# An attention and FFN kernel: x in four transfers, an earlier third context, layer-norm statistics in four groups, and two FFN tiles started ahead of the last output projection

## The edit

The transfer of x rows 4 to 15 (1536 KB) becomes two: sequences 4 and 5 at the same place, sequences 6 to 15 after the key pieces of pair 1. The context of pair 2 is issued right behind the query pieces of pair 0, where it had stood at the head of pair 1's transfers, behind the FFN weights, three constant tables and the values of pair 0. The values of pair 0 go ahead of the tables of slot 1, and the key table of slot 2 moves behind x. VectorE takes the statistics of sequences 4 and 5 where it had taken those of 4 to 15; those of 6 and 7 move into half-stage (2, 1), those of 8 to 15 into (3, 0) and (3, 1). At the end, TensorE runs `up` of tiles 1 and 2 and `turn` of tile 0 ahead of the output projection of sequence 15, and ScalarE and VectorE have the matching steps in the matching places.

```diff
--- before.py
+++ after.py
...
@@ -371,7 +371,7 @@
 
             def first_pair():
                 load_ctx(1)
-                sp.dma_start(x_all[:, 4:NB, :], x_d[4:NB].rearrange("b t d -> t b d")).then_inc(x_rest, 16)
+                sp.dma_start(x_all[:, 4:6, :], x_d[4:6].rearrange("b t d -> t b d")).then_inc(x_third, 16)
                 key_pieces(0)
                 sp.wait_ge(q_high, 1)
                 query_pieces(0, [r for r in range(NCOMB) if Q_PART[r] == 0])
@@ -379,21 +379,21 @@
                 query_pieces(0, [r for r in range(NCOMB) if Q_PART[r] == 1])
                 sp.wait_ge(q_parts, 1)
                 query_pieces(0, [r for r in range(NCOMB) if Q_PART[r] == 2])
+                load_ctx(2)
                 store_v(0)
                 sp.dma_start(w1_raw.rearrange("p (a d) -> p a d", a=8), w1_d.rearrange("(a p) d -> p a d", p=P)).then_inc(
                     w12_in, 16)
                 sp.dma_start(w2_raw.rearrange("p (a f) -> p a f", a=2), w2_d.rearrange("(a p) f -> p a f", p=P)).then_inc(
                     w12_in, 16)
+                load_v(0)
                 query_table(1)
                 key_table(1)
-                key_table(2)
-                load_v(0)
 
             def body(J):
                 if J == 0:
                     first_pair()
                 elif J < NPAIR:
-                    if J + 1 < NPAIR:
+                    if 1 < J < NPAIR - 1:
                         load_ctx(J + 1)
                     if J == 2:
 
@@ -407,6 +407,9 @@
                     query_pieces(J, range(NCOMB))
                     store_v(J)
                     key_pieces(J)
+                    if J == 1:
+                        sp.dma_start(x_all[:, 6:NB, :], x_d[6:NB].rearrange("b t d -> t b d")).then_inc(x_rest, 16)
+                        key_table(2)
                     load_v(J)
                 if J == 1:
                     wo_v = wo_d.rearrange("(x c g d) n -> x g d c n", x=HK, c=2, g=2)
@@ -601,8 +604,6 @@
                                 if grp == 6 and has_v:
                                     project_out(pv)
                                 scores_t(grp, t)
-                        if k == 7 and has_v and not has_t:
-                            project_out(pv)
                         if at == (NPAIR, 1) and k == 9:
                             transpose_xq(0)
                         if at == (NPAIR + 1, 0) and k == 9:
@@ -610,10 +611,12 @@
                         if at == (NPAIR + 1, 1) and k == 9:
                             step(0)
                         if at == (NPAIR + 2, 0) and k == 4:
+                            up(1, 1)
+                            up(2, 0)
                             transpose_xq(2)
-                            step(1)
                         if at == (NPAIR + 2, 0) and k == 9:
-                            step(2)
+                            turn(0, 0)
+                            project_out(pv)
                         if at == (2, 0) and k == 3:
 
                             pe.wait_ge(w_sq, 2)
@@ -784,7 +787,7 @@
                 def normalise(J, b):
 
                     n = 2 * J + b
-                    wait(act, ln1_factor, min(J, 2))
+                    wait(act, ln1_factor, min(J, 4))
                     wait(act, act_t_done, 2 * J)
                     nc.scalar.activation(xn[:, b, :], x_all[:, n, :], ACT.Identity, bias=nmr1[:, n:n + 1],
                                          scale=rstd1[:, n:n + 1]).then_inc(xn_ready, 1)
@@ -839,9 +842,10 @@
                     if at == (NPAIR + 1, 1):
                         step(0)
                     if at == (NPAIR + 2, 0):
+                        gelu(1, 1)
+                        gelu(2, 0)
                         xq_t_from_bank(2)
-                        step(1)
-                        step(2)
+                        transposed_out(0, 0)
 
             def round_weights(m):
 
@@ -964,7 +968,11 @@
                         ins = nc.gpsimd.tensor_tensor(low[:, src], k_rest[:, src], mid[:, src], ALU.subtract)
                     ins.then_inc(k_low, 1)
                 if J == 0:
-                    ln1_factors(4, NB, 4, 2)
+                    ln1_factors(4, 6, 4, 2)
+                if J == 2:
+                    ln1_factors(6, 8, 6, 3)
+                if J == 3:
+                    ln1_factors(8, NB, 8, 4)
                 if J == 1:
                     pool.wait_ge(w_ms, 1)
                     nc.gpsimd.tensor_tensor(small[:, 4:6], small[:, 2:4], neg_half[:, 0:2], ALU.pow).then_inc(w_rms, 1)
@@ -1022,7 +1030,7 @@
             run(body)
             for n in range(NB):
                 round_h(n)
-                if n == 1:
+                if n == 2:
                     ln2_factors(12, NB, 3)
                 if 2 <= n < 6:
                     normalise_x1(3, n - 2, n - 1)
@@ -1037,8 +1045,8 @@
             nc.vector.memset(k_split[:], 0.0).then_inc(nm_step, 1)
 
             def ln1_stats_of(n):
-                nc.vector.bn_stats(stats[:], x_all[:, n, :]).then_inc(nm_step, 1)
-                dve.wait_ge(nm_step, 2 + n)
+                nc.vector.bn_stats(stats[:], x_all[:, n, :]).then_inc(ln1_step, 1)
+                dve.wait_ge(ln1_step, n + 1)
                 nc.vector.bn_aggr(mv1[:, n, :], stats[:]).then_inc(ln1_stats, 1)
                 dve.wait_ge(ln1_stats, n + 1)
 
@@ -1050,6 +1058,7 @@
                 e = quad % 2
                 nc.vector.memset(rows_of[32 * quad:32 * quad + 32, 1 + quad // 2, e:e + 1], 1.0).then_inc(rows_step, 1)
             dve.wait_ge(rows_step, 7)
+            dve.wait_ge(nm_step, 1)
             dve.wait_ge(x_first, 16)
             for n in range(2):
                 ln1_stats_of(n)
@@ -1180,7 +1189,7 @@
                 nc.vector.tensor_copy(rows[:, :, TAIL:LEFT[0]], rows[:, :, 2 * UNIT + BLK // 2:3 * UNIT])
                 nc.vector.tensor_copy(rows[:, :, LEFT[0]:LEFT[0] + BLK], rows[:, :, 0:BLK]).then_inc(k_parts, 1)
 
-            NM0 = 1 + NB
+            NM0 = 1
 
             def body(J):
                 for u in range(2):
@@ -1200,6 +1209,8 @@
                             maximum(hk, s)
                         if hk == 3 and has_v:
                             turn_values(s - 2)
+                        if hk == 3 and at == (NPAIR + 2, 0):
+                            step(0)
                         if hk == 4 and has_v:
                             divide(s - 2)
                         if hk == 5 and has_v:
@@ -1208,6 +1219,11 @@
                             rest_of_k(J)
                         if hk == 6 and u == 1 and 0 < J < NPAIR:
                             repeat_keys(J)
+                        if hk in (5, 6) and at == (2, 1):
+                            dve.wait_ge(x_rest, 16)
+                            ln1_stats_of(hk + 1)
+                        if hk in (1, 3, 5, 7) and at in ((3, 0), (3, 1)):
+                            ln1_stats_of(8 + 4 * at[1] + hk // 2)
                         if hk == 2 and at == (2, 0):
                             weight_scales()
                         if hk in (4, 5, 6, 7) and at == (2, 0):
@@ -1228,6 +1244,8 @@
                             step(1)
                     if has_s:
                         split_maxima(s, 4 * s + NM0)
+                    if at == (NPAIR + 2, 0):
+                        step(2)
                     if has_v:
                         residual(s - 2)
                     if u == 0 and has_a:
@@ -1235,14 +1253,11 @@
                         if J == 0:
                             first_parts_of_q()
                     if at == (0, 1):
-                        dve.wait_ge(x_rest, 16)
-                        for n in range(4, NB):
+                        dve.wait_ge(x_third, 16)
+                        for n in range(4, 6):
                             ln1_stats_of(n)
-                    if at == (NPAIR + 1, 1):
-                        step(0)
                     if at == (NPAIR + 2, 0):
                         ln2_moments(12, NB)
-                        step(2)
 
             def weight_scales():
 
```

More of the change, by code:

```diff
@@ L208, in xattn_ffn @@
         y_out = k1[:, 4096:5120].bitcast(F32).rearrange("p (s d) -> p s d", s=2)
-        x_first, x_rest, x_second, id_in, wq_in, wkv_in, wo_in, w12_in = (sem(n) for n in (
-            "x_first", "x_rest", "x_second", "id_in", "wq_in", "wkv_in", "wo_in", "w12_in"))
+        x_first, x_rest, x_second, x_third, id_in, wq_in, wkv_in, wo_in, w12_in = (sem(n) for n in (
+            "x_first", "x_rest", "x_second", "x_third", "id_in", "wq_in", "wkv_in", "wo_in", "w12_in"))
         ctx_in_s, v_stored, v_staged, m_moved = map(sem2, ("ctx_loaded", "v_stored", "v_staged", "m_moved"))
@@ L216, in xattn_ffn @@
         tab_in = [sem(f"tab_in_{i}") for i in range(SLOTS)]
-        (wq_ready, wk_ready, ident_ready, const_ready, v_zero, ln1_stats, ln1_rstd, xn_ready,
+        (wq_ready, wk_ready, ident_ready, const_ready, v_zero, ln1_step, ln1_stats, ln1_rstd, xn_ready,
```

(2 more changed lines are left out.)

## The computation

```python
def layer(x, ctx, Wq, Wk, Wv, Wsk, Wsv, Wo, w1, w2):   # x, ctx: 16 x 128 x 256 f32
    hn = layernorm(x)                                  # per row, no affine
    q = heads(concat([ctx, hn]) @ Wq, 32)              # 32 query heads of 8
    keys = concat([rep4(heads(ctx @ Wsk, 8)), rep4(heads(hn @ Wk, 8))])
    vals = concat([rep4(heads(ctx @ Wsv, 8)), rep4(heads(hn @ Wv, 8))])
    scores = q @ keys.T / sqrt(8) + alibi              # causal, window 64 on ctx, 32 on hn
    x = x + (softmax(scores) @ vals).reshape @ Wo
    h = gelu(bitlinear(layernorm(x), w1))              # w1: 1024 x 256, ternary weights
    return x + bitlinear(h, w2)                        # inputs rounded to 8 bit by row
```

## Baseline

| what | value |
|---|---|
| time, median of 3 (range) | 336.75 us (335.32 to 339.6) |
| profiled execution: time, span | 336.32 us, 334.1 us |
| busy: TensorE matmul, VectorE, ScalarE, GpSimd | 260.6, 233.2, 183.8, 127.5 us (78%, 70%, 55%, 38% of the span) |
| DMA | 31.68 MB, mean 95 GB/s; 179 to 301 GB/s in the first seven slices of 8.35 us |
| chain that ended last | PE 42%, DVE 22%, ACT 14%, issue 8%, DMA 8%, SyncE's queue 3% |
| of that chain, transfers of the maxima rows (q_aug<-nm_rows) | 3%; the one issued at 90.17 us took 8.27 us, the one at 267.06 us 2.31 us |
| ScalarE's squares of the FFN weights | begin at 40.78 us, when the second weight transfer has landed |

### Profiler output for the unedited kernel

The page is one execution under the profiler, slowest core; times in us unless marked ns, Lnnn a source line. Parts: engine busy times, 40 slices in busy tenths (PEclk is TensorE's granted clock), DMA queues, the critical chain, the costliest instruction groups (busy, mean ns, idle before and its releaser), DMA issues.

```text
span 334.1 us, 8574 instructions
## 1 busy us (share of the span) xinstructions
PE 260.6 (78%) x3362; PEld 191.9 (57%) x3362; DVE 233.2 (70%) x681; ACT 183.8 (55%) x296; POOL 127.5 (38%) x207
## 2 busy tenths in 40 slices
PE   0775820877979889979979988997887975998995
PEld 0553510655756667657647656765555743675774
DVE  6178840394957686796697778679999756579772
ACT  3150650278828755663764765564543574586872
POOL 8300700484500620350260071049648522585441
PEclk9998755698999999999999999999999599899999
DMA  9996998402854251043044025014100000011111
GB/s 253 213 270 184 301 214 179 120 21 73 198 148 102 64 147 48 25 140 96 3 113 141 4 77 143 9 34 140 54 8 5 3 3 2 0 49 48 48 48 63
DMA packets 25639, 31.68 MB, mean 95 GB/s; under 512 B 3104, under 2 KB 21792, under 8 KB 25120
## 3 DMA queue, kind: packets, MB, share of 16 engines
q1 hardware_dynamic: 24496, 30.16, 33.6%
q10 hardware_dynamic: 1104, 0.98, 1.0%
HBM read 16.79 MB, written 3.15 MB: 60 GB/s over the span
## 4 chain that ended last, share of the span: by engine, by line
PE 42%; DVE 22%; ACT 14%; issue 8%; DMA 8%; SPq 3%; POOL 2%; ACTq 1%; POOLq 0%; DVEq 0%
PE psum L447 6%; PE psum L552 6%; DVE neg_max L1087 5%; ACT probs L771 4%; PE psum L460 4%; PE psum L509 3%; DMA q_aug<-nm_rows 3%; DMA q_aug<-in_L_ffn_w_dram 3%; PE psum L668 3%; PE psum L680 3%; PE psum L690 3%; DVE neg_max L1085 3%; PE psum L436 2%; ACT q_split L732 2%; PE psum L561 2%
## 5 line engine op out<-in xcount | busy, mean ns | idle before, releaser
L771 ACT ACTIVATE probs<-psum 128x512 f32<-128x512 f32 x128 | 71.3, 596 | 54.4 <-PE psum L509 37.0
L1085 DVE TENSOR_REDUCE neg_max<-psum 128x3 f32<-128x192 f32 x128 | 44.3, 346 | 39.2 <-PE psum L485 38.7
L1087 DVE TENSOR_REDUCE neg_max<-psum 128x2 f32<-128x320 f32 x128 | 61.4, 480 | 0.0
L958 POOL TENSOR_TENSOR q_split<-wq_both,q_split 64x1024 bf16<-64x1024 f32 x7 | 14.9, 2125 | 102.0 <-ACT q_split L744 102.0
L509 PE MATMUL psum<-q_aug,k_aug 121*128 121x128 bf16 x384 | 43.0, 228 | 10.6 <-ACT probs L771 5.1
L509 PEld LDWEIGHTS psum<-q_aug,k_aug 121*128 121x128 bf16 x384 | 26.7, 101 | 24.5 <-ACT probs L771 12.2
L447 PE MATMUL psum<-act_t,wq_both 128*128 128x256 f32 x128 | 34.8, 414 | 3.1 <-ACT act_t L725 2.5
L480 PE MATMUL psum<-k_aug,q_aug 118*128 118x64 bf16 x128 | 26.0, 203 | 12.3 <-DVE neg_max L1087 8.1
L485 PE MATMUL psum<-k_aug,q_aug 118*128 118x160 bf16 x128 | 30.7, 242 | 0.0
L483 PE MATMUL psum<-k_aug,q_aug 118*128 118x160 bf16 x128 | 30.7, 242 | 0.0
L447 PEld LDWEIGHTS psum<-act_t,wq_both 128*128 128x128 f32 x128 | 25.0, 207 | 7.7 <-ACT act_t L725 3.9
(11 more groups left out here) (122 smaller groups left out, 580.4 us busy)
## 6 DMA issues: line engine op xcount, KB each, us to landing
q_aug<-q_split SPq DMA_DIRECT2D x48, 128.0 KB
k_aug<-k_split SPq DMA_DIRECT2D x48, 92.0 KB
q_aug<-in_q_const_dram SPq DMA_DIRECT2D x3, 1280.0 KB, 10.2
k_aug<-in_k_const_dram SPq DMA_DIRECT2D x3, 920.0 KB, 18.7
ctx_in<-in_ctx_dram SPq DMA_DIRECT2D x8, 256.0 KB, 4.0
q_aug<-in_L_ffn_w_dram SPq DMA_DIRECT2D x2, 1024.0 KB, 8.9
out_dram<-k_aug SPq DMA_DIRECT2D x16, 128.0 KB, 1.7
x_all<-in_x_dram SPq DMA_DIRECT2D x1, 1536.0 KB, 17.5
```

The lines of the kernel that those rows point to most:

```text
L771: nc.scalar.activation(probs[:, t % 2, grp, :], bank_t[grp % 2], ACT.Exp).then_inc(exp_done, 1)
L1085: nc.vector.tensor_reduce(neg_max[:, 0:3, hk:hk + 1], bank[:, 0:192].rearrange("p (a b) -> p a b", a=3), AX.X, ALU.max, negate=True)
L1087: nc.vector.tensor_reduce(neg_max[:, 3:5, hk:hk + 1], bank[:, 192:512].rearrange("p (a b) -> p a b", a=2), AX.X, ALU.max, negate=True).the ...
```

## On the chip

Change in run time: -3.1%.

The changed kernel takes 327.14 us (median of 4 runs, 325.97 to 329.32) beside 338.18 us for the kernel before on the same chip: a ratio of 0.969, 95% interval 0.960 to 0.978. A second time, on another chip, it took 326.33 us beside 336.34 us: 0.969, interval 0.962 to 0.976. The profiled execution took 326.87 us with a span of 325.0 us, 9.1 us less than before.

What follows compares the result with a forecast made beforehand. The prediction took TensorE's waits at the two ends, before pair 2's transposes and the last output projection, as the cost. Sum: -11.4 + 1.5 - 1 + 2 - 2.5 = -11.4 us, or 325.3 us, range 318 to 331.

Steps and rivals of the forecast that it cites:

- 8.9 us for the start: Start of the kernel: the context's 11.4 us, less 1.5 us given back, plus 1 us from the queue, less 2 us statistics.
- The wait before pair 2, 11.4 us: TensorE's 12.90 us idle before pair 2's transposes: only the context is missing; issued early, it takes about 11.4 us off.
- Back through the wait for the first maxima rows, 1.5 us: Next wait, sequence 0's maxima rows: a small transfer of 2 to 8 us, mostly covered by pair 2's projections; costs 1.5 us.
- A lighter queue brings the pieces of pair 0 and the weights sooner, 1 us: SyncE's queue near the start: a lighter queue brings pair 0's pieces and the FFN weights sooner, gaining about 1 us.
- Statistics between the maxima, 2 us: VectorE, three half-stages: statistics of ten sequences, 6.7 us of work, now stand between maxima; gaps there, so 2 us charged.
- The end, 2.5 us: Last output projection: `up` of tile 2 and `turn` of tile 0 move into TensorE's 4.14 us wait, gaining 2.5 us.
- The feared slower kernel: 2.2 MB moved later delay maxima rows and pair 1's pieces, statistics lie open: about 341 us; chance of slower 0.03.

Runs made afterwards that it cites:

- start alone: The changed kernel with the end as before, so all changes to x, contexts, tables, values and statistics: 332.58 us beside 337.54 us, ratio 0.984.
- end alone: The kernel before with only the end changed, `up` of tiles 1 and 2 and `turn` of tile 0 ahead of the last output projection: 332.73 us, ratio 0.984.
- context alone: The kernel before with one edit, the context of pair 2 issued behind the query pieces of pair 0: 333.75 us, ratio 0.987.
- x whole: The changed kernel with x of sequences 4 to 15 in one transfer and its statistics, both at the old place: 325.29 us beside 326.33 us changed.

## Afterwards

### Why the prediction was right in its sum, and where its terms were off

The prediction was 325.3 us, and 327.14 us were measured. The main cause of the faster kernel is two gains of about the same size. At the start, SyncE issues the context of pair 2 before the bulk transfers, and the values of pair 0 before the tables, so TensorE no longer idles 12.90 us at the transposes of pair 2 (1.66 us after the change); the whole start alone is worth 5.0 us (332.58 beside 337.54 us). At the end, two FFN steps run in the wait for the last output projection; the end alone is worth 4.8 us (332.73 us). The prediction had 8.9 us for the start and 2.5 us for the end, 11.4 us in all; 11.0 and 10.0 us were measured. The sum came out right by luck in part: the start was put 3.9 us too high and the end 2.3 us too low.

- *The wait before pair 2, 11.4 us, put down to the context alone and counted as won.* The size of the wait was right: the transposes begin 11.2 us sooner. But most of it did not reach the end, and the context was only the larger part of the cause. With only the context moved, the transposes began 8.3 us sooner, and the kernel took 333.75 us, 3.8 us less than before, because SyncE was still held 8.36 us by one load of values behind the tables, issued the key pieces of pair 1 only from 61.32 us, and the scores then waited for them. With all of the change but the context's place, the transposes began 4.6 us sooner. The rest of the order carries the lead over that next wait: at the maxima rows of sequence 1 it is 9.8 us with the whole start alone, beside 3.7 us with the context alone. By sequence 5 little of that is left (5.1 beside 3.1 us), and the times, 332.58 us (330.26 to 334.38) and 333.75 us (333.11 to 334.13), overlap. So it is not shown that the rest of the order makes the start alone faster than the context alone. Whether the values ahead of the tables or the later key table does more was not separated.
- *Back through the wait for the first maxima rows, 1.5 us.* The size was near, the reason was not: the lead fell from 11.2 us at the transposes to 10.0 us at the exponents of sequence 0 (66.14 us before, 56.18 us after), but the products that read these rows began right behind the projections of pair 2, without a wait. It was the projections that took longer, 3.78 us at a granted clock of 0.50, beside 2.77 us at a mean of 0.69 before (`63.11 2.77 PE L447 MATMUL psum<-act_t,wq_both 128*128 128x256 f32 x8`). The wait itself was seen with the context alone, where it took 0.96 us.
- *A lighter queue brings the pieces of pair 0 and the weights sooner, 1 us.* Wrong: the first maxima were transposed at 43.90 us beside 43.87 us, and the squares of the FFN weights, which wait for the second weight transfer, began at 41.49 us beside 40.78 us. Nothing is won there.
- *Statistics between the maxima, 2 us.* Too small in most executions. The late maxima of half-stage (3, 1) cost 1.3 us in each trace with spread statistics. In three of the four, TensorE also fell to its lower clock for part of the stretch behind that wait, for another 1.5 us; in the remaining one it did not. The Trainium skill, "TensorE: Matmul & The Clock Gate", section "Part 1: The HAM clock gate", says that the slower clock is the default and activity lifts it; the trace agrees as far as the slow stretches (mean 0.70) stood behind a wait in which TensorE had been busy for 0.30 of 2.30 us, though after 0.20 of 2.20 us in another execution the clock stayed up.
- *What the sum left out.* The lead also shrank by up to 3.7 us between sequences 1 and 2, differently in each execution: the scores waited for the key pieces of pair 1 for 0.39 us in one execution of the changed kernel and 3.29 us in another, and the output projection for its weights for up to 1.55 us. The queue moves as much as before (31.70 beside 31.68 MB), only in another order: the block in SyncE's queue went from a load of values (7.20 us) to the two stores of pair 1's values (7.63 us), just ahead of these key pieces. In the chain of waits the transfers of maxima rows went from 3% to 7% of the span.
- *The end, 2.5 us.* The mechanism was right and the size too small: with the end alone `up` of tile 3 begins 3.32 us sooner. Of this, 2.7 us are the two steps moved (they ran from 284.63 to 287.34 us), and 0.7 us is the output projection, which took 1.66 us until the next product began where it now takes 0.93: it had come after an idle 4.14 us, with a mean granted clock of 0.54 in the stretch from it on, beside 1.00 with the end alone. The two steps, too, had run in that stretch. The prediction took the 1.86 us for the projection's fixed price. A filled wait does not always keep the clock up: in one of five executions with this end the projection took 1.96 us, at a mean clock of 0.56 in the stretch from it on. And 4.8 us between the medians is more than the 3.3 us of the trace; the rest stays open.
- *The feared slower kernel*, in which the 2.2 MB moved later hold up the maxima rows and pieces until all is lost, did not come; the waits for pieces and maxima rows that it named took back a few microseconds, not the whole gain.

The split of x, which the prediction counted as a gain in the queue and a loss on VectorE, is about neutral: with x whole the kernel took 325.29 us beside 326.33 us, with overlapping ranges. In the two executions of the changed kernel the split was 0.5 and 2.0 us ahead at sequence 1, and it lost 1.3 and 2.9 us in the late maxima and, in the second, their slow stretch.

### What to carry to other kernels

When one queue issues everything, a missing transfer is found at the instruction that waits, but its price is set by all that stands behind it: moving one load gained 3.8 us where the wait had been 12.90 us, and the order of the whole start 5.0 us, which is not clear of the first by the noise of these runs. Follow the next two waits before counting a removed one as won. Work that fills the wait before a short serial step can gain more than its own length where the wait had slowed TensorE's clock (here in four of five executions), and work that lengthens such a wait elsewhere can lose more (in three of four).

### What the runs showed of the hardware

The issue of a 32 KB load on SyncE's queue took 0.49 us ahead of two tables and held SyncE for 7.20 and 8.36 us behind weights and tables; in the changed kernel two stores held it for 7.63 us. A transfer of 24 KB from ScalarE's queue took 2.3 us from issue to use near the end of attention and 8.1 us while SyncE's queue moved the pieces of a pair. A wait of 2.04 us was followed by a slow stretch of TensorE in some executions (48 products in 2.76 us) and not in others (1.52 us).
